# Tail of an eight-core transformer block: three small pieces of work change engines and one store changes queue

**Profile.** How to read it: one execution, slowest core, us unless ns; L and a number is a source line. 1 busy time by engine, 2 the same in 40 slices (tenths; PEclk the granted TensorE clock), 3 DMA queues, 4 the chain that set the end, 5 groups by cost and what they waited for, 6 DMA issues and landing times.

```text
span 91.8 us, 1847 instructions; the slowest of 8 cores (90.6 to 91.8 us)
## 1 busy us (share of the span) xinstructions
PE 84.2 (92%) x741; PEld 71.8 (78%) x741; DVE 59.2 (64%) x120; ACT 46.3 (50%) x92; POOL 12.1 (13%) x22
## 2 busy tenths in 40 slices
PE   5999599999989999999999999999999999999540
PEld 5998375889879999899899976785586989979210
DVE  0002514686999899999989989796176302723980
ACT  4103454862989976998975859300000413533700
POOL 7200000003000000000000000089892000000000
PEclk9999999999999999999999999999999999999997
DMA  0999999999999999999930000000000000003036
GB/s 10 245 225 253 311 237 229 287 396 399 307 301 307 354 329 348 327 339 368 309 152 32 0 0 0 0 0 7 0 0 0 0 0 0 0 0 114 7 126 217
DMA packets 5584, 14.99 MB, mean 163 GB/s; under 512 B 788, under 2 KB 1688, under 8 KB 5576
## 3 DMA queue, kind: packets, MB, share of 16 engines
q1 hardware_dynamic: 5432, 14.73, 50.6%
q10 hardware_dynamic: 144, 0.15, 0.5%
HBM read 13.83 MB, written 1.05 MB: 162 GB/s over the span
## 4 chain that ended last, share of the span: by engine, by line
issue 39%; PE 14%; DMA 14%; SPq 13%; POOL 9%; DVE 3%; ACT 2%; DVEq 1%; POOLq 0%; ACTq 0%
DMA pc<-packC 14%; PE ps L924 4%; POOL mixed L339 3%; SPq L279 3%; POOL mixed L341 3%; SPq L294 2%; POOL mixed L343 2%; SPq L289 2%; SPq L285 2%; PE ps L945 2%; SPq L291 2%; SPq L298 1%; PE ps L903 1%; POOL agg L346 1%; PE ps L904 1%
## 5 line engine op out<-in xcount | busy, mean ns | idle before, releaser
L848 PE MATMUL ps<-xsH,wL 128*128 128x256 f32 x88 | 23.4, 289 | 0.3 <-DVE wL L532 0.3
L849 PE MATMUL ps<-xsH,wH 128*128 128x256 f32 x88 | 22.3, 277 | 0.0
L848 PEld LDWEIGHTS ps<-xsH,wL 128*128 128x128 f32 x88 | 16.5, 188 | 1.4 <-DVE wL L532 0.5
L854 PE MATMUL ps<-xsL,wH 128*128 128x256 f32 x88 | 17.3, 278 | 0.0
L849 PEld LDWEIGHTS ps<-xsH,wH 128*128 128x128 f32 x88 | 16.6, 188 | 0.0
L854 PEld LDWEIGHTS ps<-xsL,wH 128*128 128x128 f32 x88 | 13.3, 188 | 0.0
L532 DVE TENSOR_TENSOR wL<-wraw,wH 128x1024 fp32r<-128x1024 f32 x9 | 11.0, 1219 | 0.6 <-ACT wH L392 0.6
L392 ACT ACTIVATE wH<-wraw 128x1024 fp32r<-128x1024 f32 x10 | 10.5, 1054 | 0.0
L430 ACT ACTIVATE flT<-ps 128x512 f32<-128x512 f32 (+1 forms) x5 | 2.5, 509 | 15.5 <-PE ps L924 15.5
L405 ACT ACTIVATE hr<-ps 128x256 f32<-128x256 f32 x22 | 7.9, 378 | 4.7 <-PE ps L854 4.4
L903 PE MATMUL ps<-w2H,hsH 128*128 128x512 f32 (+1 forms) x25 | 9.5, 378 | 0.0
(11 more groups left out here) (150 smaller groups left out, 135.2 us busy)
## 6 DMA issues: line engine op xcount, KB each, us to landing
wraw<-w SPq DMA_DIRECT2D x10, 512.0 KB, 12.2
w2raw<-w SPq DMA_DIRECT2D x7, 512.0 KB, 18.9
x<-x SPq DMA_DIRECT2D x4, 264.0 KB, 6.4
xn<-xn SPq DMA_DIRECT2D x2, 512.0 KB, 19.3
out<-fl SPq DMA_DIRECT2D x3, 256.0 KB, 2.2
pc<-packC SPq DMA_DIRECT2D x1, 596.0 KB, 12.7
wraw<-w SPq DMA_DIRECT2D x2, 256.0 KB, 9.1
ebn<-eb SPq DMA_DIRECT2D x1, 512.0 KB, 19.9
```

What stands on the lines that cost most here:

```text
L848: pe.matmul(to, lo, xsH[:, f], start=(f == 0 and m == 0 and not last), stop=False, skip_group_check=True)
L849: pe.matmul(to, hi, xsH[:, f], start=False, stop=False, skip_group_check=True)
L854: ins = pe.matmul(to, wH[:, i % WRING, at:at + P], xsL[:, f], start=False, stop=(last and f == FT - 1), skip_group_check=True)
```

**Timings so far.**

| | before |
|---|---|
| time, median of 2 runs | 94.15 us (93.08 to 95.22) |
| time of the profiled execution | 93.63 us |
| its span, slowest core (all: 90.6 to 91.8) | 91.8 us |
| PE busy | 84.2 us (92%) |
| DVE (VectorE) busy | 59.2 us (64%) |
| ACT (ScalarE) busy | 46.3 us (50%) |
| POOL (GpSimd) busy | 12.1 us (13%) |

**Computes.**

```python
x = x + ffn0(conv0(x))                      # grouped convolution, then gated FFN with 4-fold tiled weights
# second stage: per-sample mixed 1x1 convolution, then routing over 64 experts
att  = softmax(mlp(cond))                   # (32, 8)
flat = einsum('boi,bih->boh', einsum('bk,koi->boi', att, weight), x) + (att @ bias_k)[:, :, None]
flat = flat.reshape(T, 1024)                # T = 32 * 64 rows
scores = softmax(flat @ router_weight.T + router_bias)
topk_w, topk_idx = top_k(scores, 8)
w_sum  = topk_w.sum(-1, keepdims=True)
w_dense = zeros((T, 64)) with topk_w at topk_idx
x = x + flat * w_sum + w_dense @ expert_bias
```

**Patch.**

`agb` times the sum of the eight, one column per pair, is computed by GpSimd instead of ScalarE. The second pair's turned weights are copied and rounded by VectorE instead of ScalarE; VectorE does this and the second pair's inversion ahead of its scaling of the second pair. ScalarE's sum of the second pair's exponentials moves ahead of its scaling. The first pair's right half is no longer finished by VectorE: ScalarE multiplies it by the inverse into `fl`, GpSimd adds the residual, and ScalarE's own queue issues its store; SyncE stores the other four parts.

```diff
@@ -312,8 +312,9 @@
                 sp.dma_start(xn[:, p], xn_d[p]).then_inc(in_xn[p], 16)
             sp.wait_ge(yT_ps, 1)
             sp.dma_start(ebn[:], eb_d).then_inc(in_eb, 16)
-            for n, (p, cols) in enumerate(PARTS):
-                sp.wait_ge(fin_ok, n + 1)
+            for done, n in enumerate((0, *range(2, len(PARTS)))):
+                p, cols = PARTS[n]
+                sp.wait_ge(fin_ok, done + 1)
                 sp.dma_start(out[p][:, cols], fl[:, p, cols]).then_inc(stored, 16)
             sp.wait_ge(stored, 16 * len(PARTS))
 
@@ -352,6 +353,14 @@
             pool.wait_ge(zero_agg, 1)
             for p in range(PAIRS):
                 mixing(p)
+            for p in range(PAIRS):
+                pool.wait_ge(agg_ok, 3 * p + 3)
+                pool.wait_ge(sum8_ok, p + 1)
+                pool.tensor_tensor(sm[:, p, 5:6], sm[:, p, 3:4], agb[:, p:p + 1], ALU.mult).then_inc(agw_ok, 1)
+            _, cols, _, _ = part(1)
+            pool.wait_ge(half_ok, 1)
+            pool.wait_ge(x1_ok, 2)
+            pool.tensor_tensor(fl[:, 0, cols], fl[:, 0, cols], x1[:, 0, cols], ALU.add).then_inc(fin1_ok, 1)
 
 
         @block.scalar
@@ -432,8 +441,6 @@
 
             def scale(p):
 
-                act.wait_ge(sum8_ok, p + 1)
-                act.activation(sm[:, p, 5:6], agb[:, p:p + 1], ACT.Copy, scale=sm[:, p, 3:4]).then_inc(agw_ok, 1)
                 act.wait_ge(flat_ps, 2 * p + 1)
                 act.wait_ge(agw_ok, p + 1)
                 to = ps[:, flat_bank(p, 0), :]
@@ -502,9 +509,14 @@
             turned(3)
             turned(4)
             exps(1)
+            sum_exps(1)
             scale(1)
-            round_weights(1)
-            sum_exps(1)
+            act.wait_ge(rs_ok, 1)
+            act.wait_ge(mix_ps, 2)
+            _, cols, _, own = part(1)
+            act.activation(fl[:, 0, cols], ps[:, flat_bank(0, 1), own], ACT.Copy, scale=sm[:, 0, 2:3]).then_inc(half_ok, 1)
+            act.wait_ge(fin1_ok, 1)
+            act.dma_start(out[0][:, cols], fl[:, 0, cols]).then_inc(stored, 16)
 
 
         @block.vector
@@ -732,9 +744,10 @@
             finish(0)
             logits_max(1)
             route(1)
+            dve.wait_ge(wT_ps, 2)
+            dve.tensor_copy(wT[:, 1], ps[:, router_bank(1), P:2 * P]).then_inc(wT_ok, 1)
+            invert_sum(1)
             scale(1)
-            finish(1)
-            invert_sum(1)
             for n in range(2, len(PARTS)):
                 finish(n)
```

More of the change, by code:

```diff
@@ L212, in build @@
                              "rep_ok", "kept_ok"))
-        rs_ok, sum_ok, sum8_ok, agw_ok, exH_ok, exL_ok, wT_ps, wT_ok, mix_ps, scaled_act, scaled_dve, fin_ok = (
-            sem(n) for n in ("rs_ok", "sum_ok", "sum8_ok", "agw_ok", "exH_ok", "exL_ok", "wT_ps", "wT_ok", "mix_ps", "scaled_act", "scaled_dve", "fin_ok"))
+        rs_ok, half_ok, fin1_ok, sum_ok, sum8_ok, agw_ok, exH_ok, exL_ok, wT_ps, wT_ok, mix_ps, scaled_act, scaled_dve, fin_ok = (
+            sem(n) for n in ("rs_ok", "half_ok", "fin1_ok", "sum_ok", "sum8_ok", "agw_ok", "exH_ok", "exL_ok", "wT_ps", "wT_ok", "mix_ps", "scaled_act", "scaled_dve", "fin_ok"))
         block = ctx.enter_context(nc.Block())
```

**Predicted.** The prediction took the last stores as the bound: 768 KB instead of 512 KB adds 0.6 us, replacing the compute's 0.2 us, up to +1 with slow GpSimd. From runs of 93.08 to 95.22 us it gave 94.4 us, range 93.4 to 95.5.

**Outcome.** Slower: a run takes 0.7% more time than it did.

The changed kernel takes 94.08 us (median of 27 runs), the kernel before, timed beside it, 93.41 us (26 runs). The ratio is 1.007, with a 95% interval of 1.0053 to 1.0087: +0.65 us, the medians differ by 0.67. The profiled execution took 93.79 us, its spans are 90.9 to 91.9 us (before 90.6 to 91.8). Some executions of every kernel are slower, with a lower granted clock on one or more cores; the medians in us count them, the ratios leave them out.

The account below looks back on a forecast made before the run.

Parts of the forecast that it names:

- the stores bound the end and not the engines: Tail: the stores' +0.6 us replaces the compute's 0.2 us instead of adding to it.
- 768 KB at 350 GB/s instead of 512: Last stores: 768 KB from 89.45 at some 350 GB/s end 0.6 us later than the last 512 KB did before.
- the end of the old stream as 91.1 us: Kernel before: the last 512 KB filled the DMA engines at 292 to 389 GB/s from about 89.4 to 91.1.
- its own 91.7 for the new end: Changed kernel: 768 KB of stores starting at 89.45 end near 91.7, 0.6 us later than before.
- The absolute figure of 94.4: Whole kernel: 94.4 us predicted from runs of 93.08 to 95.22 us, with +0.6 us for the stores.
- the product costs about the same on GpSimd: Second pair's routing: a one-column addition took 0.19 us on GpSimd, so ScalarE's scaling still ends near 86.7.
- the first mixing: Tail, after the rounding moves to VectorE: the first mixing matmul starts at most 0.1 us earlier.
- the last finishes would end 0.2 us later: VectorE's last parts: the second mixing waits for VectorE's scaling, so they end near 89.55 instead of 89.33.
- the moved half would be issued with the others: First pair's second half: passes ScalarE and GpSimd, its store issued near 89.2 instead of 87.48, with the others.
- 1.91 had been allowed as the worst: GpSimd's work on the moved half: its 128x520 product took up to 1.91 us; slow GpSimd makes it up to +1.
- The way to the other side: Tail: one finish less on VectorE and earlier mixing end the last parts sooner, stores overlap without loss; then 93.4 us.

**Why the prediction was right.**

The main cause: the store of the first pair's second half, 256 KB, was issued 1.2 us later than before and joined the last 512 KB in one stream, which was 0.7 us longer. With this store left out of the changed kernel the ratio to before fell from 1.007 to 1.0013; with this store alone delayed in the kernel before, it rose to 1.0105. Times "behind the turning matmul" count from the matmul that turns the second pair's weights.

- That the stores bound the end and not the engines. It held. The engines' last finish came 0.08 us later, and the end of the span lay another 0.40 behind it. With VectorE finishing the half itself again and the other parts of the change kept, the last finish was 0.23 us late and yet the ratio was 1.0008 (0.9983 to 1.0032), and the end of the span lay 7.58 us behind the maximum of the second pair's logits, before 7.67: the part whose store opens the last stream was not late there, and the stores of the later parts queue behind it.
- The size: 768 KB at 350 GB/s instead of 512, hence +0.6 us and 94.4 us. Measured +0.65 us and 94.08 us. Full slices ran at 333 to 389 GB/s on core 2, and the engines were full for 2.2 us where 1.5 were needed before. The agreement is in part luck. The prediction read the end of the old stream as 91.1 us, but its row of DMA rates falls to 21 GB/s at 90.9; with 90.9, its own 91.7 for the new end would have given +0.8. Against that, the new stream ran somewhat faster than 350 GB/s (2.15 us instead of 2.25) and opened some 0.1 us sooner than before, where the prediction had it 0.05 later.
- The absolute figure of 94.4 less 0.6 starts from 93.8, which rests on two runs of before (93.08 and 95.22); against the 93.41 of 26 runs, +0.6 is 94.0. The Trainium skill's page "DMA: Bandwidth & Descriptors", section "Specifications", gives about 358 GB/s as a core's limit at the memory. The added 256 KB in 0.7 us are 375 GB/s here, 5% above it, and one slice of 0.2 us reached 430 before; the measured rate decides.
- That the product costs about the same on GpSimd. It held for the time at which the scaling starts, 0.17 us ahead of the turning matmul in both. The product itself took 0.19 us instead of 0.29, but GpSimd began it 0.14 us after the record of VectorE's sum had ended, ScalarE 0.03 us after it, and that took back the 0.1 us.
- That the first mixing (the matmul of the turned weights with the experts' biases) would come at most 0.1 us earlier. It came 0.09 earlier, 0.73 us behind the turning matmul instead of 0.82.
- That the last finishes would end 0.2 us later. This term was too large: 0.08. Rounding, inverting and scaling were added with full durations (0.27, 0.15, 0.81), but on VectorE each began before the record of the one ahead had ended: 85.39, 85.60 and 85.67, with the end at 86.47, so 1.08 us for three records that sum to 1.24. The sum took the stores in place of this term, so its size hardly entered the forecast.
- That the moved half would be issued with the others, near 1.7 us behind the old point. It was issued sooner, 1.2 us behind it. ScalarE's multiplication took 0.68 us and GpSimd's addition of 128x512 took 1.27, where 1.91 had been allowed as the worst. The store was issued 2.57 us behind the turning matmul (87.60 less 85.03), before 1.35 (87.48 less 86.13), and 0.24 us behind the store that opens the last stream. It was late enough to miss the time in which the DMA engines had nothing else to move, and that decided.
- The way to the other side, the last parts sooner and the stores overlapping without loss, came true in its first half only: the last three finishes began 0.12 us sooner. The DMA engines were full from the first store of the stream to the last, so 256 KB more made it longer.

**What to carry to other kernels.**

Near the end of a kernel, count bytes from the first store that keeps the DMA engines full to the last, and compare the time that they need with the time of the compute that still runs beside them. A finish that frees early bytes is worth its place on a busy engine: handing it to slower engines moved 256 KB from an idle stretch into the last stream, which cost 0.7 us, and the finishes behind it began only 0.12 us sooner. Some lateness of the compute (here 0.23 us) is then free, as long as the part that opens the stream is not late. What remains to be tried is an earlier finish of the part that opens the stream with the other half still stored early; no run here did that.

**What was not expected of the hardware.**

- VectorE fits a 0.75 us finish into a wait of 0.42 us and starts the next step only about 0.16 us later: with the finish in front, the rounding of the turned weights began 0.52 us behind the matmul that turns them (85.47 less 84.95), without it 0.36. Its records overlap by some 0.08 us: the rounding, from 85.39 for 0.29 us, ends at 85.68, and the inversion starts at 85.60.
- Stores issued by two queues at once all land later: 2.1 us from issue to landing before, 2.3 to 2.8 us with the 768 KB on SyncE's and ScalarE's queues. The time is shared, so no one store looks guilty. With the same 768 KB all issued by SyncE the stores landed in 2.2 us, and yet the kernel took about the same time (ratio 1.0087 against 1.007): there the last store was issued 0.4 us later instead. All are landings on core 2.
